# Reordered work of four engines in the mixing stage of a perceiver layer

**Profile.** The page is one execution under the profiler, slowest core; times in us unless marked ns, Lnnn a source line. Parts: engine busy times, 40 slices in busy tenths (PEclk is TensorE's granted clock), DMA queues, the critical chain, the costliest instruction groups (busy, mean ns, idle before and its releaser), DMA issues.

```text
span 1182.7 us, 27576 instructions
## 1 busy us (share of the span) xinstructions
PE 951.8 (80%) x9101; PEld 718.7 (61%) x9102; DVE 711.4 (60%) x1444; ACT 556.1 (47%) x1186; POOL 718.4 (61%) x1025
## 2 busy tenths in 40 slices
PE   4656999999999999985587969656417999999994
PEld 3334677777777777763244636343305888888883
DVE  5423677777777777763849396862373663633343
ACT  0322566666666666652246463615104545454541
POOL 8389766666666666670226261664869999700495
PEclk9887899999999999997797989877657999999997
DMA  8000011111111111520000000210244555321325
GB/s 287 0 19 19 28 40 40 36 45 36 37 43 36 37 43 36 171 61 1 0 1 0 1 1 1 72 36 1 72 151 145 171 154 143 109 67 44 107 75 165
DMA packets 61194, 74.79 MB, mean 63 GB/s; under 512 B 4192, under 2 KB 54496, under 8 KB 60896
## 3 DMA queue, kind: packets, MB, share of 16 engines
q1 hardware_dynamic: 53728, 49.07, 13.9%
q0 software_dynamic: 7424, 25.17, 6.6%
HBM read 53.78 MB, written 20.45 MB: 63 GB/s over the span
## 4 chain that ended last, share of the span: by engine, by line
PE 62%; POOL 14%; DVE 9%; issue 6%; ACT 6%; DMA 1%; SPq 1%; DVEq 0%; POOLq 0%; ACTq 0%
PE PS L729 11%; PE PS L1168 10%; PE PS L1184 9%; PE PS L1665 6%; PE PS L1636 6%; PE PS L1653 6%; PE PS L1626 5%; PE PS L1680 4%; POOL arena L298 3%; POOL routed L345 1%; PE PS L1684 1%; DVE arena L1553 1%; PE PS L1594 1%; ACT arena L1438 1%; PE PS L1616 1%
## 5 line engine op out<-in xcount | busy, mean ns | idle before, releaser
L729 PE MATMUL PS<-arena 128*128 128x256 f16 (+2 forms) x1248 | 205.9, 331 | 49.4 <-POOL arena L298 41.6
L729 PEld LDWEIGHTS PS<-arena 128*128 128x128 f16 x1248 | 124.7, 106 | 128.9 <-POOL arena L298 44.1
L1438 ACT ACTIVATE arena<-PS 128x640 f16<-128x640 f32 x128 | 90.1, 704 | 185.1 <-PE PS L1684 185.1
L1130 DVE TENSOR_TENSOR arena<-arena 128x1024 f16<-128x1024 f32 x46 | 95.0, 2077 | 105.2 <-ACT arena L1026 105.2
L1534 DVE SCALAR_TENSOR_TENSOR arena<-PS,arena 128x640 f16<-128x640 f32 x128 | 105.4, 823 | 75.8 <-ACT arena L1438 75.8
L298 POOL TENSOR_TENSOR arena<-arena 128x512 f16<-128x512 f32 (+1 forms) x64 | 78.9, 1247 | 93.7 <-ACT arena L548 31.5
L1168 PE MATMUL PS<-arena 128*128 x1104 | 124.6, 273 | 11.2 <-issue 10.5
L1184 PE MATMUL PS<-arena 128*128 128x256 f16 x1104 | 126.4, 275 | 1.3 <-DVE arena L1113 0.7
L1168 PEld LDWEIGHTS PS<-arena 128*128 128x128 f16 x1104 | 105.9, 98 | 29.9 <-issue 17.2
L1563 DVE TENSOR_REDUCE arena<-PS 128x2 f32<-128x514 f32 x128 | 88.5, 692 | 55.9 <-PE PS L1653 55.9
L1184 PEld LDWEIGHTS PS<-arena 128*128 x1104 | 107.1, 99 | 17.2 <-issue 3.3
(11 more groups left out here) (228 smaller groups left out, 1763.4 us busy)
## 6 DMA issues: line engine op xcount, KB each, us to landing
arena<-in_ctx_t SPq DMA_DIRECT2D x64, 257.0 KB, 2.8
arena<-in_w POOLq DMA_DIRECT2D x16, 1024.0 KB, 6.2
returned<-arena SPq DMA_DIRECT2D x1, 5888.0 KB, 24.1
arena<-routed SPq DMA_DIRECT2D x23, 256.0 KB, 2.8
returned<-arena SPq DMA_DIRECT2D x23, 256.0 KB, 2.2
arena<-in_b SPq DMA_DIRECT2D x23, 128.0 KB, 3.2
arena<-in_w_all SPq DMA_DIRECT2D x1, 2312.0 KB, 12.7
arena<-in_x SPq DMA_DIRECT2D x4, 512.0 KB, 7.6
```

Of the source, the lines that this page charges most:

```text
L729: ins = te.matmul(out, lhs(a), rhs(b), start=n == 0, stop=n == last)
L1438: s.activation(PT[:, HI], PS[:, 6:8].rearrange("p a n -> p (a n)")[:, 0:5 * P], ACT.Copy, scale=P_SCALE).then_inc(pt_hi, 1)
```

**Old kernel.**

- time, median of 3 runs: 1185.0 us (1183.71 to 1185.56)
- profiled execution: 1184.5 us, span 1182.7 us
- busy share of the span: PE 80%, DVE 60%, ACT 47%, POOL 61%
- chain that ended last: PE 62%, POOL 14%, DVE 9%, issue 6%, ACT 6%
- mixing stage: about 550 to 894 us of the span

**Reference program.**

```python
x = x + xattn(layernorm(x), ctx_1024, ctx_1024)    # 16 heads, 257 context rows
x = x + rwkv(layernorm(x))                         # the mixing stage
x = x + moe(layernorm(x))                          # 8 experts, the best 2 for each row

# rwkv: first half
h = rmsnorm(x, ln1_w); sh = shift(h)
xk, xv, xr = (h * m + sh * (1 - m) for m in (time_mix_k, time_mix_v, time_mix_r))
k, v, r = xk @ W_key, xv @ W_value, sigmoid(xr @ W_recept)
# per step t, with ew = exp(-exp(time_decay)):
out = (a + exp(u + k) * v) / (b + exp(u + k) + 1e-8)
a, b = ew * a + exp(k) * v, ew * b + exp(k)        # arguments of exp clipped to +-20
x = x + (r * out) @ W_out
# second half
h = rmsnorm(x, ln2_w); sh = shift(h)
k2 = square(relu((h * mk2 + sh * (1 - mk2)) @ W_key2))          # width 1024
x = x + sigmoid((h * mr2 + sh * (1 - mr2)) @ W_recept2) * (k2 @ W_value2)
# head of the expert part
gate = softmax(layernorm(x) @ w_gate.T); top_k(gate, 2)
```

**Patch.**

- TensorE computes the first row tile of the value product (`k2 @ W_value2`) right after the keys, tile by tile of `k2`, ahead of the next chunk's transposes; tiles 1 and 2 follow, and tile 3 comes after the output product `W_out`. Of the next chunk's six projections, two instead of four come ahead of the transposes of `h2N`; in round 0 two come still earlier. In round 4 the value product takes each of the eight parts of `k2` for all four row tiles as soon as it is there, interleaved with the keys.
- GpSimd takes over the clipping of exp(u+k) from VectorE and makes the products exp(u+k)v earlier, those of half 0 in the round before. In round 4 it splits the first expert's `W1` before the low parts of `k2`, and issues one scatter after each of these; `W2` is split after the last scatter.
- ScalarE's norms of the routing rows (`xn3`) and of `xl` go to other places; `x3T` stays in float32, is multiplied with the float32 gate weights `wg` (8 matmuls a chunk in place of 24), and its low part on VectorE goes away.
- VectorE ends the first half (`time_end`) ahead of the second (`channel_end`). The rows for the scatter (`rows_u`), `rs1` and `shift1` have two buffers, and each chunk's scatters a semaphore of their own. The counts (`takers`, `places`) of chunks 0 and 1 move to the next round's start, those of chunk 2 into round 4.

The diff, cut to its core (functions that were only renamed or moved are left out; `mix2f` for the second mixing product is now `top`):

```diff
-        rows_u = place("rows_u", at["rows_f"], [2, CT], U32)
+        rows_u = place("rows_u", at["rows_f"], [2, 2, CT], U32)
...
-        x3T = place("x3T", at["hN"], [KC, 2, CN], F16)
+        x3T = place("x3T", at["hN"], [KC, CN])
...
+            def euv_of(a, o):
+                pool.wait_ge(kvr_out, a * 6 + 3 * o + 1)
+                own.link(g.tensor_scalar(eu[:, o], eu[:, o], EM20, E20, ALU.max, ALU.min))
+                pool.wait_ge(kvr_out, a * 6 + 3 * o + 2)
+                g.tensor_tensor(euv[:, o], eu[:, o], vS[:, o], ALU.mult).then_inc(rwf, 1)
...
                 if tm:
-                    euv_of(0)
-                if cm:
-                    k2_lo_of(range(3))
-                if tm:
-                    rw_lo_of(0)
-                if nx:
+                    euv_of(s, 1)
+                if s < NC:
                     if cm:
-                        k2_lo_of(range(3, 6))
-                    first_rs(s + 1)
+                        k2_lo_of(range(3))
+                    if tm:
+                        rw_lo_of(0)
+                    if nx:
+                        if cm:
+                            k2_lo_of(range(3, 6))
+                        first_rs(s + 1)
+                        if cm:
+                            k2_lo_of(range(6, FC))
+                    elif cm:
+                        k2_lo_of(range(3, FC))
+                    if s >= 3:
+                        scatter(s - 3, 0)
+                    if tm:
+                        rw_lo_of(1)
+                    if s >= 3:
+                        scatter(s - 3, 1)
+                    if tm:
+                        pool.wait_ge(y_var, s + 1)
+                        g.tensor_tensor(rs2, ve2, neghalf[:, 0:CT], ALU.pow).then_inc(y_rs, 1)
+                    if nx:
+                        euv_of(s + 1, 0)
+                    if tm:
+                        pool.wait_ge(h2_t, s + 1)
+                        difference(d2T, h2T).then_inc(d2_t, 1)
                     if cm:
-                        k2_lo_of(range(6, FC))
...
+                        third_rs()
+                elif s == NC:
                     pool.wait_ge(h2_n, NC)
                     split_w1(NE - 1)
-                if cm:
...
+                    for f in range(FC):
+                        k2_lo_of([f])
+                        scatter_tile(1, f // CT, f % CT)
+                    third_rs()
+                    scatter(2, 0)
+                    scatter(2, 1)
+                else:
+                    scatter(NC - 1, 0)
+                    scatter(NC - 1, 1)
                     split_w2(NE - 1)
             first_rs(0)
+            euv_of(0, 0)
             chunk_steps(step)
-            for n in range(2):
-                scatter(NC - 1, n)
-            pool.wait_ge(routed_sent, NC * (2 * CT * 16))
+            for c in range(NC):
+                pool.wait_ge(routed_sent[c], 2 * CT * 16)
...
+                if tm and cm:
+                    value_out(s, 1)
+                    gate_out(s, 1)
                 if rt:
+                    third_norm()
                     act.wait_ge(x3_ps, r + 1)
                     for k in range(KC):
-                        ins = a.activation(x3T[:, k, HI], PS[:, 2 + k], ACT.Copy)
-                    ins.then_inc(x3_hi, 1)
+                        ins = a.activation(x3T[:, k], PS[:, 2 + k], ACT.Copy)
+                    ins.then_inc(x3_out, 1)
                 if cm:
                     for p in range(2):
                         act.wait_ge(r2_ps, c * 2 + p + 1)
-                        a.activation(r2N[:, 2 * p:2 * p + 2], PS[:, 6 + p].rearrange("p (a n) -> p a n", a=2), ACT.Tanh,
+                        a.activation(r2N[:, 2 * p:2 * p + 2], PS[:, 5 + p].rearrange("p (a n) -> p a n", a=2), ACT.Tanh,
                                      scale=0.5 / WS).then_inc(r2_out, 1)
                     relu(0)
                     for f in range(1, FC + 1):
...
                         square_hi(f - 1)
                         if f == 3 and tm:
                             rw_high(0)
-                        if f == 6 and rt:
+                        if f == 4 and rt:
                             scores_out()
+                        if f == 6 and s == NC:
+                            exponent()
                 else:
                     if tm:
                         rw_high(0)
                     if rt:
                         scores_out()
+                        exponent()
                 if nx:
                     front_rows(s + 1)
                     front_high(s + 1)
+                if tm and s:
+                    first_norm(s)
                 if tm:
                     rw_high(1)
-                if nx:
...
+                if rt and s < NC:
+                    exponent()
                 if tm:
+                    if s == 0:
+                        key_out(1, 0)
                     act.wait_ge(y_rs, s + 1)
                     for i in range(CT):
                         ins = a.activation(h2N[:, i], yN[:, i], ACT.Copy, scale=rs2[:, i:i + 1])
                     ins.then_inc(h2_n, 1)
                 if nx:
-                    key_out(s + 1, 1)
-                    first_norm(s + 1)
+                    if s:
+                        key_out(s + 1, 0)
+                    value_out(s + 1, 0)
                 if tm:
                     act.wait_ge(h2_ps, s + 1)
                     for k in range(KC):
                         ins = a.activation(h2T[:, k, :, 1:], fold(PS[:, H2_BANKS[k]]), ACT.Copy, scale=vec[:, LN2, k:k + 1])
                     ins.then_inc(h2_t, 1)
                 if nx:
-                    value_out(s + 1, 1)
-                    gate_out(s + 1, 1)
+                    gate_out(s + 1, 0)
+                    key_out(s + 1, 1)
...
+                if c >= 2:
+                    dve.wait_ge(routed_sent[c - 2], 2 * CT * 16)
+                v.tensor_copy(rows_u[:, c % 2], rows_f).then_inc(rows_ready, 1)
...
+                if s == 1:
+                    wkv_below(s, 0)
                 if cm:
                     dve.wait_ge(d2_t, s)
+                    need(dve, mix2_lo, c * 4)
                     for m, col in ((0, MK2), (1, MR2)):
                         for k in range(KC):
-                            need(dve, mix2_lo, c * 4 + 2 * m + k - 1)
-                            v.scalar_tensor_tensor(fold(mix2f[:, k]), fold(d2T[:, k]), vec[:, col, k:k + 1], h2T[:, k, :, 0:SQ],
+                            v.scalar_tensor_tensor(fold((mix2f, top)[m][:, k]), fold(d2T[:, k]), vec[:, col, k:k + 1], h2T[:, k, :, 0:SQ],
                                                    ALU.mult, ALU.add).then_inc(mixed2, 1)
+                if s in (NC - 1, NC):
+                    places(s - 3)
                 if tm:
-                    wkv(s, 0)
-                if rt:
-                    dve.wait_ge(x3_hi, r + 1)
-                    for k in range(KC):
-                        ins = v.tensor_tensor(x3T[:, k, LO], PS[:, 2 + k], x3T[:, k, HI], ALU.subtract)
-                    ins.then_inc(x3_lo, 1)
+                    if s != 1:
+                        wkv_below(s, 0)
+                    wkv_ratio(s, 0)
                 if nx:
                     front(s + 1)
                 if tm:
-                    wkv(s, 1)
-                if nx:
+                    wkv_below(s, 1)
+                    if s == 0:
+                        front_low(1)
+                    wkv_ratio(s, 1)
+                if nx and s:
                     front_low(s + 1)
-                if cm:
...
                 if rt:
+                    gates_shift(r)
+                if s >= NC:
                     gates(r)
                     places(r)
+                if tm:
+                    time_end(s)
+                if cm:
+                    channel_end(s, c)
+                if rt and s < NC:
+                    gates(r)
...
+                if s in (NC - 1, NC):
+                    takers(s - 3)
                 if rt:
                     pe.wait_ge(xn3_done, r + 1)
                     pe.wait_ge(kvr_out, 6 * min(s + 1, NC))
...
                     transposed((2, 3), xn3[:, r % 2], x3_ps)
                 if cm:
                     pe.wait_ge(mix2_lo, c * 4 + 4)
-                    need(pe, x2_var, c)
-                    rows_out(6, lambda i: [(lambda part, k=k: mix216[:, 1, k, part, P * i:P * (i + 1)], w(k, WR2, D)) for k in range(KC)], r2_ps)
+                    need(pe, val_in, 2 * c)
+                    rows_out(5, lambda i: [(lambda part, k=k: mix216[:, 1, k, part, P * i:P * (i + 1)], w(k, WR2, D)) for k in range(KC)], r2_ps)
                 def key(f):
                     if 1 <= f < 3:
-                        pe.wait_ge(r2_out, c * 2 + f)
+                        pe.wait_ge(r2_out, c * 2 + 3 - f)
                     if f >= 3:
                         pe.wait_ge(relu_out, c * 8 + f - 2)
```

(109 more changed lines are left out.)

170 lines of the change are left out of this document (61 added, 109 removed).

**After the run.** New time over old: 0.9703, so faster.

The changed kernel takes 1149.3 us (median of 4 runs, 1147.7 to 1151.1) beside 1184.4 us of the kernel before in the same comparison: ratio 0.9703, 95% interval 0.9682 to 0.9724. That is 35.1 us less.

What follows compares the result with a forecast made beforehand. The prediction took the handovers between engines in the mixing stage, not any engine's work, as the limit. It summed 1185 - 20 (rounds) - 17 (tail) = 1148 us, and said 1150 us, range 1134 to 1168 us.

Steps and rivals of the forecast that it cites:

- 20 us from the rounds: Mixing rounds: value tiles about 10 us, projections about 14 us, VectorE's order some 3 us, less 7 us taken back.
- Value tiles in the gaps, 10 us for three: Rounds: three value tiles of 3.3 us, started in gaps ahead of the next transposes, should recover about 10 us.
- Two projections in round 0, 5.5 us: Round 0: two projections, 5.50 us, fill a TensorE wait for GpSimd; about 14 us together with the later rounds' projections.
- Two projections behind the h2 transposes in two rounds, the other 8.5 us: Two later rounds: projections behind the h2 transposes cover the wait for mixed low parts; about 14 us with round 0's.
- VectorE's order, 3 us: Rounds: VectorE ending the first half ahead of the second shortens an 8.7 us wait by some 3 us.
- 7 us taken back: Two rounds: h2 transposes have 5.50 us less cover and will partly wait themselves; 7 us taken off the gain.
- The tail, 17 us: End of mixing: values following k2, counts out of the way and two row-number buffers bring the last landing some 17 us sooner.
- That the values follow k2: Tail: the last value product, 13.09 us, started only when all k2 was there; following k2 is part of the 17 us.
- GpSimd's scatters between the low parts: Tail: these scatters were expected to take some of the value product's gain; no separate size given.
- That the counts of chunk 2 stood in the way: Tail: the last chunk's transposes sit behind these counts, after 19.34 us of idle; moving them is part of the 17 us.
- the second buffer: Tail: row numbers in two buffers, part of bringing the last landing some 17 us sooner; no separate size given.
- The way to a slower kernel: GpSimd, with clipping and scatters added, paces keys and values every round; expert weights come late: about 1192 us; slower 0.06.

**Why the prediction was right, and where it was right by the wrong reason.**

**The main cause.** The kernel went from 1184.4 to 1149.3 us because the hand-overs between engines in the mixing stage were shortened; TensorE's busy time in it and in the experts stayed at 478 to 479 us. Half of the gain, 17.8 us, lies in the chunk rounds and half, 17.4 us, in the tail between round 4's products and the first expert matmul. In the rounds the order of TensorE and VectorE carries most of it: with both put back in rounds 1 to 3 the kernel took 1160.2 us, 12.0 us above the changed kernel. In the tail most of it, 11.7 us, lies between the end of the value product and the last chunk's transposes. The tail hangs on GpSimd's order above all: with that alone put back from round 4 on (chunk 1's scatters and W1's split ahead of the norm scales, W2's split ahead of the last sixteen scatters) the kernel took 1166.0 us, 18.1 us above the changed kernel.

**The sum.** The prediction said 20 us from the rounds and 17 us from the tail, 1148 us, and named 1150 us with 1134 to 1168 us; measured were 17.8 and 17.4 us, and 1149.3 us. No engine's work was the limit, as it said: the idle stretches shrank while the busy time stayed. That the rounds came so near was luck in part: the terms for the value tiles and for round 0 were 10.1 us too high together, and those for the rest of the rounds 7.9 us too low.

**Value tiles in the gaps, 10 us for three.** The mechanism held, the size was off. With the first value tile alone put behind the next chunk's transposes the kernel took 1154.2 us, 5.4 us more. A tile is 2.6 us at a granted clock of 1.00 (653.40 to 656.00 us in the changed kernel), not 3.3 us: the block of four tiles it was taken from, 13.09 us, ran at a granted clock of 0.81 (831.19 to 844.28 us in the kernel before). And only two rounds have transposes to put it ahead of.

**Two projections in round 0, 5.5 us.** This step failed. The first transposes of the `h2` rows start at 605.22 us after and 605.35 us before, and with round 0's projections and VectorE's low part of their rows put back the kernel took 1145.7 us, not more than with the change. The projections need the low part of their rows early, VectorE waits 5.35 us for it with half 1's ratio behind it, and the output product starts 5.3 us later than before (595.66 instead of 590.33 us).

**Two projections behind the h2 transposes in two rounds, the other 8.5 us; VectorE's order, 3 us; and 7 us taken back.** The 7 us were for a wait that did not come: in rounds 1 and 2 the h2 transposes start with no wait, before and after. In round 3 their wait fell from 8.7 to 4.2 us, and with the order of TensorE and VectorE put back it was 8.8 us; which of the two engines did it was not tried. The waits that the projections were to cover, 3.57 and 6.99 us for the mixed low parts ahead of the products of rounds 2 and 3, are gone. But the norm of the routing rows now comes late, and the prediction named neither this wait nor its place. Ahead of round 3 the transposes of these rows wait 4.85 us for it. Ahead of round 4 TensorE waits 6.09 us for chunk 1's counts and then 5.82 us for the norm, 11.9 us where it had waited 8.79 us for low parts. With 5.4 us for the value tiles and nothing for round 0, 12.4 us of the rounds' 17.8 us are left for the terms of this step and for changes the prediction did not price; the sum had 4.5 us for them.

**The tail, 17 us.** The amount was right and the reasoning only in part.

- That the values follow k2 held: with round 4's value product in one block the kernel took 1157.1 us, 9.2 us more. GpSimd's scatters between the low parts, which the prediction feared, took nothing from it: in round 4 of the changed kernel TensorE waits for no low part.
- That the counts of chunk 2 stood in the way, read from 19.34 us of TensorE's idle time, was right in part. In the kernel before they did hold the last transposes: the norm was ready at 854.76 us and the transposes started at 863.86 us, behind the counts. But with the gates, the counts and the single buffer of row numbers put back the kernel took 1146.9 us, no longer than the changed one. Their late place costs nothing once the gates are done when the norm is. Before, the gates were late and slow: their exp stood behind the norm in ScalarE's list (854.67 us), and the split of W2 on GpSimd ran beside them, so that they took 8.7 us instead of 3.8 us. The prediction named neither. The same run shows no gain of the second buffer, and from the last transposes to the experts the kernel takes 29.9 us beside 30.1 us before.
- GpSimd's order is what the prediction left out; it named the weight splits only as a risk for the experts. In the kernel before the split of W1 cost little, about 3 us, since it had begun beside the value product: it held one short VectorE instruction ahead of the norm scales for 1.9 us, and the scales started at 851.33 us with their input ready at 850.27 us. Once the values end early it costs much more. With GpSimd's old order in the changed kernel the input is ready at 821.9 us, but chunk 1's eight scatters run until 825.65 us and then the split of W1, and the norm scales start at 834.87 us; in the changed kernel the input is ready at 825.3 us and they start at 825.37 us. The split of W2 ahead of sixteen scatters adds 4.8 us behind the last transposes. The Trainium skill says in "PSUM — Partial Sum Buffer", section "Engine vs sequencer instructions", that the queue of GpSimd is strictly first in, first out. These traces agree: GpSimd starts the norm scales 13.0 us after their input is ready with the scatters and the split ahead of them in the list, and 0.1 us after it without.

**The pieces do not add up, and need not.** GpSimd's order put back costs 18.1 us and the value product in one block 9.2 us, more than the 17.4 us of the tail together. The tail lasts 83.6 us in the kernel before, 82.6 us with GpSimd's order old, 76.7 us with the value block old (791.40 to 868.09 us), and 66.2 us with both new. So interleaving the values brings about 10 us where GpSimd's order is new, and GpSimd's order 16 us where the values are interleaved. Where the other is old, each brings less, about 1 us and 7 us; these two are rough, since the kernel before differs in more than these two (counts, exp, buffers), and no run has just both of them put back.

**The way to a slower kernel**, GpSimd as the pace of keys and values and late expert weights, did not come: the low parts cost TensorE waits of at most 3.0 us, and the expert stage keeps its length, 287.6 us beside 288.8 us.

**Open.** Up to 6 us of the rounds' gain is left after the order of two engines is put back. It may lie with the clipping on GpSimd, the earlier exp(u+k)v, or ScalarE's places; these were not tried apart. TensorE's order and VectorE's in rounds 1 to 3 were put back only together, and so were the two splits and the eight scatters in GpSimd's order; the earlier exp of the gates was never put back.

**What to carry to other kernels.**

Read the engine that ends a wait, then look at what stands ahead of the releasing instruction in its own list and what runs beside it. The 19 us wait at the counts looked like a matter of TensorE's order; behind it were an exp queued behind a norm and a weight split beside the gates, and with these out of the way the place of the counts was worth nothing. Work with no one waiting for it, such as a split of weights for the next stage, belongs into its engine's idle stretch or behind the last instruction that others wait for: putting GpSimd's old order back cost 18.1 us. Two changes on one chain are to be tried together as well as apart: a place in a list that costs some 3 us while other work covers it (the split of W1 before) can hold up everything once that work is gone.

**What the runs showed of the hardware.**

A small VectorE operation can last as long as a GpSimd operation that runs beside it. The kernel before, VectorE's timeline in the tail:

```profile
848.15 2.06 DVE L697 TENSOR_SCALAR arena<-arena 128x4 f32<-128x4 f32 x1
...
854.91 0.18 DVE L613 TENSOR_REDUCE arena<-arena 128x4 f32<-128x32 f32 x1 [4.32 <-ACT arena L536]
...
855.35 1.19 DVE L615 TENSOR_TENSOR arena<-arena 128x32 f32<-128x32 f32 x1
...
856.91 4.28 DVE L619 TENSOR_TENSOR arena<-arena 128x256 f32<-128x256 f32 x1
...
871.11 0.42 DVE L619 TENSOR_TENSOR arena<-arena 128x256 f32<-128x256 f32 x1
```

and GpSimd's at the same time:

```profile
845.28 4.90 POOL L321 TENSOR_TENSOR arena<-arena 128x2048 f16<-128x2048 f32 x1
...
851.33 1.05 POOL L404 TENSOR_TENSOR arena<-arena 128x4 f32<-128x4 f32 x1
...
854.60 1.90 POOL L320 TENSOR_SCALAR arena<-arena 128x2048 f16<-128x2048 f32 x1
856.58 4.33 POOL L321 TENSOR_TENSOR arena<-arena 128x2048 f16<-128x2048 f32 x1
```

L619, 256 elements, takes 4.28 us from 856.91 us and ends 0.3 us after GpSimd's L321 (856.58 to 860.91 us); at 871.11 us, with GpSimd only issuing scatters, the same line takes 0.42 us. L615 takes 1.19 us and ends with L320. L613, a reduction with one input, takes 0.18 us in the middle of L320. The Trainium skill, "SBUF — State Buffer", section "Who interferes with whom", has this as an exclusive lock on a shared port pair: a VectorE instruction with two SBUF inputs blocks against a GpSimd instruction that reads SBUF, for the whole of the one that came first, and `tensor_reduce` does not; these rows agree. The split cost chunk 2's gates some 5 us in this way, but the run with these gates put back behind the second half, and the splits elsewhere, shows no such row: there L619's counterpart takes 0.42 us. The split of W1 met an instruction with one input in the same way: L697 in the kernel before, a `tensor_scalar` of 4 elements ahead of the norm scales (L404), takes 2.06 us from 848.15 us and ends with GpSimd's first L321 (845.28 to 850.18 us); its counterpart in the changed kernel, with GpSimd idle, takes 0.17 us.
